# POOL writes mask chunk 1 one head earlier, and one adjacency load is queued behind the transposes of both crossed chunks

### What does this kernel compute?

```python
# x: (4096, 256)   adj: (4096, 4096)   Wks, Wqs, Wvs: (8, 256, 64)   Wo: (8, 64, 256)
adj1 = jnp.maximum(adj, eye)
q, k, v = (einsum('nd,hdk->hnk', x, W) for W in (Wqs, Wks, Wvs))
scores = einsum('hqk,hmk->hqm', q, k) * 64 ** -0.5
scores = scores + 0.01 * eye - 1e16 * (1.0 - adj1)
att = softmax(scores, axis=-1)
x = layernorm(x + einsum('hqm,hmk,hko->qo', att, v, Wo))

h_neigh = (adj / (adj.sum(axis=1, keepdims=True) + 1e-5)) @ x
out = relu(h_neigh @ W_neigh.T + b_neigh + x @ W_self.T + b_self)
x = layernorm(x + out)
```

### What does the change do?

In the tile's head 5, SP issues the load of adjacency chunk 3 behind the transposes of both crossed chunks (and ahead of that of the half chunk), where it stood between the two. POOL writes the mask of chunk 1 in head 5, behind the low planes of both crossed chunks and ahead of the half chunk's, where it stood in head 6 behind the high plane. The order in which mask chunks are counted follows.

```diff
-    MASK_COUNT = {0: 1, 2: 2, 1: 3, 3: 4}
+    MASK_COUNT = {0: 1, 1: 2, 2: 3, 3: 4}
...
                 if live(g1):
                     cross_high(g1, 1)
                     cross_low(g1, h1, 1)
+                if live(g1):
+                    cross_high(g1, 0)
+                    cross_low(g1, h1, 0)
                 if h == 5 and more:
                     next_piece(t + 1, 3)
                 if live(g1):
-                    cross_high(g1, 0)
-                    cross_low(g1, h1, 0)
                     cross_half(g1, h1)
...
                     plane_high(g1, h1)
                 if h == 5 and more:
                     write_mask(t + 1, 0, diagonal)
-                if h == 6 and more:
-                    write_mask(t + 1, 1, diagonal)
                 if live(g1):
                     plane_low(g1, h1, 1)
                 if h == 6 and more:
                     write_mask(t + 1, 3, diagonal)
                 if live(g1):
                     plane_low(g1, h1, 0)
+                if h == 5 and more:
+                    write_mask(t + 1, 1, diagonal)
+                if live(g1):
                     half_low(g1, h1)
                 if h == 5 and more:
                     write_mask(t + 1, 2, diagonal)
```

### Where does the old version spend its time?

How to read it: one execution, slowest core, us unless ns; L and a number is a source line. 1 busy time by engine, 2 the same in 40 slices (tenths; PEclk the granted TensorE clock), 3 DMA queues, 4 the chain that set the end, 5 groups by cost and what they waited for, 6 DMA issues and landing times.

```text
span 2831.9 us, 84348 instructions
## 1 busy us (share of the span) xinstructions
PE 2755.3 (97%) x26632; PEld 1992.6 (70%) x26632; DVE 2103.6 (74%) x4551; ACT 2288.3 (81%) x3970; POOL 1844.4 (65%) x1350
## 2 busy tenths in 40 slices
PE   8999899999999999999999999999999999899999
PEld 4447677777777777777777777777777777645555
DVE  2367788888888888888888888888888888645555
ACT  3258788888988998998988998999988888745664
POOL 0027788888888888888888888888888888500000
PEclk9999999999999999999999999999999999999999
DMA  7729999999999999999999999999999999936674
GB/s 195 162 57 170 169 187 190 191 191 189 191 190 188 191 191 189 191 191 190 191 191 189 192 193 191 191 191 192 191 190 189 190 190 188 179 148 224 260 258 148
DMA packets 1454467, 530.10 MB, mean 187 GB/s; under 512 B 1398864, under 2 KB 1424720, under 8 KB 1449296
## 3 DMA queue, kind: packets, MB, share of 16 engines
q1 hardware_dynamic: 1454416, 529.47, 88.7%
HBM read 168.56 MB, written 16.78 MB: 65 GB/s over the span
## 4 chain that ended last, share of the span: by engine, by line
PE 57%; SPq 19%; issue 7%; DMA 7%; POOL 6%; ACT 3%; POOLq 0%; DVE 0%; ACTq 0%; DVEq 0%
PE banks L620 16%; PE banks L666 8%; PE banks L789 8%; SPq L343 7%; PE banks L638 6%; SPq L339 6%; PE banks L649 6%; DMA crossT<-prob 4%; POOL prob L509 4%; PE banks L575 4%; SPq L349 2%; ACT prob L856 2%; PE banks L778 2%; PE banks L658 2%; DMA flank<-in_adj_dram 2%
## 5 line engine op out<-in xcount | busy, mean ns | idle before, releaser
L1063 DVE CUSTOM_DVE_ANT_0 prob<-banks,addmask 128x1024 f32<-128x1024 f32 x1024 | 1248.1, 1219 | 389.2 <-PE banks L620 289.1
L856 ACT ACTIVATE prob<-prob,neg_max 128x1024 f32<-128x1024 f32 x1024 | 1165.9, 1140 | 7.2 <-DVE neg_max L1070 7.2
L509 POOL TENSOR_TENSOR prob<-prob,flank 128x1024 f16<-128x1024 f32 x512 | 1088.4, 2140 | 58.5 <-ACT flank L863 29.4
L620 PE MATMUL banks<-kstack,q_sb 128*128 128x512 f16 x4096 | 1012.0, 380 | 3.0 <-DVE vstack L1030 1.4
L620 PEld LDWEIGHTS banks<-kstack,q_sb 128*128 128x128 f16 x4096 | 382.0, 98 | 317.4 <-DVE chunk_max L1063 4.5
L666 PE MATMUL banks<-vstack,crossT 128*128 128x128 f16 x8192 | 543.2, 219 | 42.0 <-DMA crossT<-prob 41.3
L1075 DVE TENSOR_TENSOR probT<-banks,probT 128x512 f16<-128x512 f32 x768 | 523.9, 682 | 15.2 <-ACT probT L875 3.2
L503 POOL CAST flank<-prob 128x1024 f16<-128x1024 f32 x256 | 265.4, 1037 | 413.8 <-ACT prob L856 351.4
L666 PEld LDWEIGHTS banks<-vstack,crossT 128*128 128x128 f16 x8192 | 478.2, 98 | 50.6 <-DMA crossT<-prob 50.4
L649 PEld LDWEIGHTS banks<-vstack,probT 128*128 128x128 f16 x6144 | 407.9, 98 | 125.7 <-DVE wreg L1090 2.0
L649 PE MATMUL banks<-vstack,probT 128*128 128x128 f16 x6144 | 469.0, 219 | 1.6 <-DVE probT L1075 1.6
(11 more groups left out here) (88 smaller groups left out, 1862.9 us busy)
## 6 DMA issues: line engine op xcount, KB each, us to landing
flank<-in_adj_dram SPq DMA_DIRECT2D x128, 512.0 KB, 4.5
addmask<-in_adj_dram SPq DMA_DIRECT2D x16, 2048.0 KB, 7.7
flank<-in_adj_dram SPq DMA_DIRECT2D x16, 2048.0 KB, 9.3
q_sb<-q_tiles SPq DMA_DIRECT2D x128, 128.0 KB, 3.7
q_tiles<-vstack SPq DMA_DIRECT2D x64, 128.0 KB, 2.5
kstack<-vstack SPq DMA_DIRECT2D x16, 512.0 KB, 7.4
crossT<-flank SPq DMA_TRANSPOSE x512, 3.3
crossT<-prob SPq DMA_TRANSPOSE x512, 3.3
```

What stands on the lines that cost most here:

```text
L509: pool.tensor_tensor(low_plane(h, i), prob[:, h % 2, first:first + CHUNK], high_plane[:, i, :], ALU.subtract).then_inc(plane_low_ready[i], 1)
L620: mm = pe.matmul(score_ps[c % 2][:, b, :], q_sb[:, h // HH, part, h % HH, :], kstack[:, h, c * CHUNK + b * SUB:c * CHUNK + (b + 1) * SUB], ...
L856: act.activation(cols, cols, ACT.Exp, bias=neg_max[:, h % 2:h % 2 + 1], accum_out=chunk_sum[:, h % 2, c:c + 1]).then_inc(exp_ready, 1)
L1063: dve.tensor_tensor_reduce(prob[:, h % 2, cols], score_ps[c % 2].rearrange("p b n -> p (b n)"), addmask[:, cols], 1.0, LOWEST, ALU.add, AL ...
```

### How long did it take before?

| what | value |
|---|---|
| time, median of 3 runs | 2827.6 us (2822.31 to 2830.2) |
| the profiled execution's own time | 2833.68 us |
| its span | 2831.9 us |
| PE busy | 2755.3 us, 97% |
| ACT busy | 2288.3 us, 81% |
| DVE busy | 2103.6 us, 74% |
| POOL busy | 1844.4 us, 65% |
| hardware DMA queue | 88.7% of 16 engines |
| mean granted clock of PE | 0.996 |

### What happened to the run time?

About level: a run takes 0.28% less time than it did.

| | before | after |
|---|---|---|
| time, median of 15 runs each | 2829.38 us (2822.31 to 2835.22) | 2820.94 us (2816.81 to 2825.36) |
| profiled execution: its own time, span | 2833.68 us, 2831.9 us | 2824.46 us, 2822.7 us |
| PE busy | 2755.3 us | 2755.9 us |
| POOL waiting for an adjacency load | 2.5 us | 15.6 us |

The ratio is 0.9972 (95% interval 0.9963 to 0.9981): 8.4 us faster, where 23 us were forecast.

What follows compares the result with a forecast made beforehand. PE was taken to bound the attention. Of 0.56 + 0.31 = 0.87 us lost per tile, 0.75 was kept as gain; with 31 tiles that is 23 us: 2827.6 - 23 = 2804 us, range 2791 to 2823.

Steps and rivals of the forecast that it cites:

- What the change removes: In head 6, PE's wait for crossed chunk 2's low plane, queued behind the load, goes: 0.56 us per tile.
- The turns that open head 7: After head 6's slot, these PE turns take 1.35 us instead of 1.04; the 0.31 us per tile should be regained.
- How much there was to gain: In head 6's slot and the turns after it, PE loses 0.56 + 0.31 = 0.87 us per tile.
- What takes its place: Half chunk's transpose behind the load and POOL's later planes become the limit; 0.75 of 0.87 us per tile is kept.
- Chunk 1's mask: On POOL, counted as nothing: POOL does it in either place.
- The way to the other side: POOL finds chunk 3 not landed, head 7 slips: 1.3 us per tile lost against 0.87, 2841 us; slower has chance 0.08.

### Why was the prediction wrong?

The direction was right and the size was not: 2804 us (2791 to 2823) was forecast from a base of 2827.6 us, and 2820.94 us was measured, inside the range, near its end, but with about a third of the forecast gain. In runs beside each other the change brings 8.4 us of the 23 us.

**What the change removes: right, in one step by luck.** The prediction said that PE waits in head 6 for the low plane of crossed chunk 2 (one of the two chunks that the DMA turns whole, each as a high and a low float16 plane), because its transpose is queued behind the 512 KB load, and that it would land in time once ahead of it. It does: it lands 3.1 us after its issue instead of 4.5, at 13.40 us after the start of head 5's slot, where PE wants it at 14.5. PE's mean wait of 1.09 us per tile went to zero. The turns that open head 7, where the prediction saw another 0.31 us, came in time too: they take 1.04 us on average, against 1.34 us before.

But the prediction let this transpose go out 1.3 us earlier, at about 1607.9 instead of 1609.21. It overlooked that the high plane's transpose still stands ahead of it:

```profile
1607.88 1.24 SPq L339 DMA_TRANSPOSE crossT<-flank  x1
```

The low plane's goes out only 0.43 us earlier on average (10.27 us after the start of head 5's slot, against 10.70). With the 4.3 us to landing that the prediction allowed, it would have come at 1609.21 - 0.43 + 4.3 = 1613.08, just too late for the 1612.94 at which PE was to want it. What brought it in time is the quicker landing behind no load, which the prediction left out of its sum.

**How much there was to gain: too small, by the choice of tile.** The prediction took 0.87 us per tile from one tile whose slot of head 6 was 8.90 us. That was the shortest slot of head 6 in tiles 1 to 30. Their mean excess was 9.57 - 8.34 = 1.23 us in head 6 and 8.64 - 8.34 = 0.30 us in head 7, 1.53 us in all. This error made the forecast gain smaller, and so hid part of the next one.

**What takes its place: the step that failed.** The prediction kept 0.75 of 0.87 us, which leaves 0.12 us for the transpose of the half chunk (the half of chunk 1 that the DMA turns), now behind the load, and for POOL's later planes. No row stood behind the 0.12 us. PE's wait for the half chunk alone is 0.76 us per tile. The load went from a place ahead of one urgent transpose to a place ahead of another. The half chunk's transpose now goes out 0.6 us behind the load, takes 5.0 us to land instead of 3.3, and arrives at 17.46 us where PE wants it at 16.7. Before, it arrived 0.8 us before PE wanted it. The margin of the transpose that would stand behind the load in the new order had to be priced like the wait that was removed. The price was in the old trace too: the first transpose behind the load, the high plane of crossed chunk 2, took 5.0 us there (issued at 9.36, landed at 14.34), while the prediction's 4.3 us was that of the second. Of the 1.33 us per tile that heads 6 and 7 still take over 8.34 us each, this wait is the largest part; the scores of chunk 2 in head 6, 0.15 us late, and small delays of PE in both heads make up the rest.

**The main cause of the measured outcome** is that the load's bytes in SP's queue now delay the next waited-for transpose: 1.09 us of waiting per tile was traded for 0.76 us. With the load cut to an eighth of its columns and the new order kept, PE's wait for the half chunk vanished and the kernel took 2803.65 us. With the same cut in the old order the wait for the crossed chunk fell to 0.05 us per tile and it took 2807.17 us, so with so few bytes the order matters by 3.5 us only. The load part of the change alone, at full size, gave 2822.54 us, the whole gain, and its mask part alone 2831.17 us, nothing (ratio 0.9996, 0.9982 to 1.0009). On each DMA engine the descriptors of one queue are taken in the order of the queue, says the Trainium skill, "DMA: Bandwidth & Descriptors", section "Queues, rings and completion order". The trace agrees: the half chunk's transpose takes 5.0 us to land behind a whole load, 3.1 us behind a short one at the same place in the queue, and 3.1 us with the whole load put behind it (issued at 11.90, landed at 14.99).

**Chunk 1's mask: rightly counted as nothing, for a partly wrong reason.** The prediction said that POOL does it in either place and so counted nothing. In truth, once the crossed chunk is in time, the mask's old place makes PE wait 0.59 us per tile at the scores of chunk 3 (seen with the load moved and the mask left in its old place), and its new place removes that. At full size of the load this is worth nothing, because PE then only reaches the half chunk earlier and waits there longer.

**The way to the other side: seen rightly, and small.** The prediction's rival was that POOL would find chunk 3 of the adjacency not landed, so that PE would lose 1.3 us per tile in head 7. POOL did wait for that load, 15.6 us over the kernel against 2.5 before, and its mask of chunk 3 starts 0.7 us later in the tile (16.68 against 15.96 us). At most a little of it reaches PE: its second scores of head 7 come 0.09 us late per tile, and with the load cut to an eighth of its columns in the new order, where POOL's mask of chunk 3 doesn't wait, they come 0.17 us late, so even the 0.09 us isn't shown to be the load's. When the load was put behind the half chunk as well, that path became the limit: PE's second scores of head 7 came 2.17 us late per tile, and the kernel took 2872.9 us.

**How well the traces carry the sum.** Single executions scatter, before the change from 2822.31 to 2835.22 us, and the two profiles alone say little. Before and after differ by 70.65 - 70.57 = 0.08 us per tile, 2.4 us over tiles 2 to 30, of the 9.2 us between their spans. Of the rest 3.5 us lie in the first tile (76.5 against 73.0 us) and 3.4 us behind the start of the last head's slot. In the first tile the kernel before shows PE at the lower of its two clock levels, 1.2 GHz, in two short stretches (granted clock 0.50 from 223.2 to 226.4 us and from 260.7 to 263.9 us, 0.96 over the tile, in which PE is busy for 71.2 of 76.5 us). The kernel after has 1.00 over its first tile. By estimate 0.04 of 76.5 us is 3 us, most of that difference.

Over many executions the clock has a share too. Of the 26 executions of the kernel before that were timed beside the experiments, 11 had a mean granted clock of 0.996 or 0.997, and they took 2831.8 us on average; of the 15 of the change one did. At 0.998 the means are 2827.6 us (12 executions) and 2821.0 us (9), 6.6 us apart. So about 2 of the 8.4 us go with the clock, and no run shows whether the change itself raised it.

Taking with before and after the two kernels that have one part alone, the tile is 70.73 us (before 70.65, and the mask part alone 70.81) against 70.50 us (after 70.57, and the load part alone 70.43). That is 0.23 us, times 31 tiles 7 us, near the 6.6 us at equal clock.

### What carries over to other kernels?

A bulk load moved back in a queue doesn't go away: list the transfer that will stand directly behind it, its landing time with the load's delay added (here 5.0 us instead of 3.1), and when its reader wants it. Where each neighbour in the queue has a reader within a microsecond, moving the load trades one wait for another (here 1.09 us for 0.76). In this case fewer bytes in that stretch removed both waits; the same bytes in smaller pieces, or from another queue, were not tried. And read a wait from the mean over the repeats, not from one of them.

### What was not expected of the hardware?

The load holds the queue in two ways. The first transpose behind it is issued in the usual time (1.24 us) and lands late, 5.0 us after its issue. The second is held at the issue itself: 2.42 us on average before the change (2.04 to 2.90) and 2.21 us after it, where such an issue mostly takes 1.23 to 1.28 us. The transpose issued just ahead of the load is not held: it lands after 3.1 us. With an eighth of the bytes, in the new order, both effects were gone (issues of 1.24 and 1.23 us, landing after 3.1 us).
